# Forming the pixel variance and the first tokens of a tokenizer on ScalarE and GpSimd in place of VectorE

## The chip, the cores and the metric

The kernel runs on the 8 cores of one Trainium2 chip. Each core works on 16 of the 128 images by itself; the cores exchange nothing. The metric is the device time in microseconds (us) of the slowest core. TensorE (PE) multiplies matrices and writes its results into PSUM, which has eight banks of 128 partitions by 512 float32 words in this kernel. VectorE (DVE), ScalarE (ACT) and GpSimd (POOL) work element by element; SyncE (SP) issues the transfers.

## The reference, cut to what matters

The input holds 128 images with 64 channels and 64 x 64 pixels. The first layer, the tokenizer, turns each image into 256 tokens of 64 channels, one for each patch of 4 x 4 pixels:

```python
reduce_feats = x.mean((3, 5))                      # mean of each patch, per channel
unf = ...                                          # the 16 pixels of each patch
q  = _ln(reduce_feats, ln_q_w, ln_q_b) @ Wq.T      # layer norm over the 64 channels
kv = _ln(unf, ln_kv_w, ln_kv_b) @ Wkv.T            # layer norm of each pixel over the 64 channels
attn = softmax(q * scale @ k over the 16 pixels)   # 8 heads
return reduce_feats + aggre @ proj_w.T + proj_b
```

`_ln` takes the mean and the variance over the channels. Two more layers follow: a linear attention over the 256 tokens of an image, and a block with causal attention and eight experts. The change touches the tokenizer alone.

## The kernel before, in words

**Stages.** The kernel has four stages: a (the tokenizer), b (the linear attention), c (the causal attention) and d (the experts). Every engine runs its own program; inside a block, `take_turns` merges the programs of the stages in an order written out by hand (`first_schedule`, `second_schedule`). The first block holds all of stage a and the beginning of stage b, whose turns come among the last steps of a. Then come a barrier of all engines and the second block with the rest of b, c and d. An engine works through its program strictly in order; between engines there are only counting semaphores. An operation waits until a named count is reached (`wait_ge`) and raises its own count when it ends (`then_inc`).

**The tokenizer.** It treats a pair of images at a time, t = 0 to 7 (`PAIRS`), with the channels of both on the 128 partitions, and the pixels of a pair in eight chunks of 512, p = 0 to 7 (`CHUNKS`). A step t does, in eight turns p, the keys and products of pair t, the preparation of pair t + 1 (statistics and q), and the values and the softmax of pairs t - 1 and t - 2 (`value_turn`). There are ten steps, and something before and behind them.

- Mean and variance of each pixel: TensorE forms the mean over the channels (`mean_statistics`, turn 4, into the bank pMU) and the mean of the squares (`square_statistics`, turn 6, into pEX) from the pixels and from squares that ScalarE made (`squares`). ScalarE squares the mean (`mean_squares`, MSQ). VectorE subtracts (`pixel_var`, L642, turn 7, in front of the product of that turn) into VAR. ScalarE clamps at zero (`variance_guard`, L401, SDP), and later takes logarithm and exponential (`pixel_log` L362, `pixel_rstd` L377).
- q: TensorE takes the mean of the patch sums (`q_mean`, turn 1), VectorE subtracts it (`q_centre`, L635, CEN), ScalarE squares (`q_squares`, L348, CSQ), TensorE forms the variance (`q_var`, turn 3), ScalarE takes logarithm and exponential (`q_log` L355, `q_rsd` L369), GpSimd multiplies (`q_norm`, L267), ScalarE applies scale and bias (`q_affine`, L383), TensorE projects (`q_project`, turn 7), ScalarE copies (`q_copy`, L389).
- Keys and values: TensorE (`keys_values`, L554 and L558), two banks for each. VectorE multiplies keys by q (`products`, L650), values by softmax weights (`values`, L658), and adds over each patch (`value_sums`, L666).
- Softmax: TensorE sums the products (`logits`, L537, turn 1), VectorE scales and takes the maximum (L680, L682), GpSimd subtracts it (`shift`, L273), ScalarE exponentiates (L415), VectorE sums (L687), GpSimd applies the rest (L281, L288), TensorE spreads the weights over the partitions (`spread_weights`, L576), ScalarE copies them out of PSUM (`copy_weights`, L407).
- Token sums: patch sums of pairs 0 and 1 come from VectorE (`first_sums`, L700), of the others from GpSimd in four levels (L244, L250, L258, L261), into a ring of five tiles SUM.
- Output: TensorE projects the gathered values of pair t - 3 in turn 0 (`project`, L482, into the upper half of the bank pM). VectorE adds bias and patch sums (`h1_sum`, L672, end of turn 0) and writes the tile h1 that stage b reads. `q_mean` waits for it (`h1_ready`), as it stands in front of the next use of that bank. The eighth and last `h1_sum` is the last operation of the tokenizer, and the last projection that stage b does in the first block (L1039) waits for all eight.

`spread_weights` and `square_statistics` wait for `var_ready`, since they write into pEX.

Of the kernel before, what the change touches and what calls it, by code (L numbers as in the profile page):

```python
# [86 lines left out]
def tiles_of(nc, ctx, stage):  # L87


    def tile(name, shape, dt=F32):  # L90
# [9 lines left out]
           "wt_ready h1_ready").split()  # L100
# [4 lines left out]
def tokenize_phase(nc, functions, ctx, sem, S, banks, early_tiles, x, wpack, cpack, h1):  # L105
# [126 lines left out]
    def gpsimd(pool):  # L232
# [29 lines left out]

        def q_norm(t):

            pool.wait_ge(S["rsq_ready"], t + 1)
            wait(pool, "xa_ready", t)
            nc.gpsimd.tensor_tensor(XN[:], CEN[:], RSQ[:], ALU.mult).then_inc(S["xn_ready"], 1)  # L267
# [23 lines left out]
        def step(t):  # L291
            for p in range(CHUNKS):
                if p == 0 and has(t + 1) and t + 1 >= DVE_SUMS:
                    rows_in_fours(t + 1, 1)
                    columns_in_fours(t + 1)
                if p == 2 and has(t - 1):
                    shift(t - 1)
# [19 lines left out]
        for t in range(0, PAIRS + 2):  # L317
            yield from step(t)

    def scalar(act, prepare_next):  # L320
# [75 lines left out]

        def variance_guard(t):
# [29 lines left out]
        variance_guard(0)  # L427

        def step(t):
            for p in range(CHUNKS):  # L430
                tv, j = value_turn(t, p)
                if p % 2 == 0 and has(tv):
                    copy_weights(tv, j)
                    copy_weights(tv, j + 1)
                if p == 0 and has(t + 1):
# [6 lines left out]
                if p == 2 and has(t - 1):  # L442
                    exponent(t - 1)
                if p == 3:
# [14 lines left out]
                if p == 7 and has(t + 1):  # L459
                    q_copy(t + 1)  # L460
                    variance_guard(t + 1)
# [3 lines left out]
        for t in range(0, PAIRS + 2):  # L465
            yield from step(t)

    def tensor(pe, prepare_next):
# [16 lines left out]
        def q_mean(t):  # L485
# [6 lines left out]
            wait(pe, "h1_ready", t - 3)  # L492
# [30 lines left out]
        def square_statistics(t):  # L523

            pe.wait_ge(S["xsq_ready"], 4 * t + 4)
            wait(pe, "var_ready", t)
# [38 lines left out]
        def spread_weights(t, m):  # L565
# [5 lines left out]
            if m > 0:  # L571
                wait(pe, "var_ready", min(t + 3, PAIRS))
# [49 lines left out]
    def vector(dve, prepare_next):  # L622
# [14 lines left out]
        def pixel_var(t):  # L637

            dve.wait_ge(S["stats_ready"], t + 1)
            dve.wait_ge(S["msq_ready"], t + 1)  # L640
            wait(dve, "sdp_ready", t)
            nc.vector.tensor_tensor(VAR[:], pEX[:], MSQ[:], ALU.subtract).then_inc(S["var_ready"], 1)  # L642

# [24 lines left out]

        def h1_sum(t):

            dve.wait_ge(S["pj_mm"], t + 1)
            nc.vector.scalar_tensor_tensor(h1[:, NPATCH * t:NPATCH * (t + 1)], pM[:, 256:512], proj_bias16[:], SUM[t % 5][:],  # L672
                                           ALU.add, ALU.add).then_inc(S["h1_ready"], 1)
# [37 lines left out]
        pixel_var(0)  # L711
# [3 lines left out]
        def step(t):  # L715
            for p in range(CHUNKS):
# [3 lines left out]
                if p == 7 and has(t + 1):  # L720
                    pixel_var(t + 1)
# [11 lines left out]
                if p == 0 and has(t - 3):  # L733
                    h1_sum(t - 3)
# [5 lines left out]
        h1_sum(PAIRS - 1)  # L740
# [1774 lines left out]
```

## Time and profile before

| | us |
|---|---|
| median of 3 runs | 559.57 |
| lowest and highest | 558.8 and 560.59 |
| profiled execution, whole | 560.53 |
| profiled execution, span of its slowest core | 558.7 |
| spans of the eight cores | 553.4 to 558.7 |
| busy: PE, DVE, ACT, POOL | 475.4, 384.3, 294.2, 275.6 |

The span is the time from the first to the last instruction of a core in the profile; the whole time has a little more around it. A busy time is the sum of an engine's own work, whatever it is hidden behind. In the rows below a number at the start of a line is the start of the instruction in us from the start of the span, the next is its duration, and what stands in square brackets is the time that the engine sat idle before it and who released it. "a_" is the prefix of the tokenizer's tiles, "bank" is a PSUM bank. An engine can begin an operation a little before its last one has ended, so starts can lie closer together than durations.

### The profile page before, as it was taken

The numbers are of one execution on the slowest core, as the hardware profiler recorded it, in microseconds if no ns is written. First come the engines' busy times: TensorE is split into PE (matmuls) and PEld (weight loads), VectorE is DVE, ScalarE is ACT, GpSimd is POOL, SyncE is SP. The second block draws the span as 40 slices with busy tenths as digits, with TensorE's granted clock in tenths as the row PEclk, the third lists the DMA queues.
The fourth block names the chain that finished last, engine by engine and source line by source line (L and its number), as shares of the span: only waits on it lengthen the run. The fifth ranks groups of instructions, "written<-read, shape, count | busy, mean of one in ns | idle before, by whom it ended". The sixth has DMA issues, their size and how long they took to land. (4 is left out here: it accounts for less than half of the span.)

```text
span 558.7 us, 11269 instructions; the slowest of 8 cores (553.4 to 558.7 us)
## 1 busy us (share of the span) xinstructions
PE 475.4 (85%) x4076; PEld 283.9 (51%) x4076; DVE 384.3 (69%) x728; ACT 294.2 (53%) x692; POOL 275.6 (49%) x255
## 2 busy tenths in 40 slices
PE   1789999999989677865997999998758889999997
PEld 1344555555444335643866778776423334444443
DVE  2555899999999695887487595976455575545453
ACT  3366666756643434742467576586634434444342
POOL 0047677568221223783345364656454464666551
PEclk9999999999999795857699999999876999999999
DMA  8980042140000002001201011039200627767600
GB/s 226 337 279 2 2 152 80 74 152 1 3 1 2 1 2 82 11 0 39 77 19 22 2 39 39 23 69 202 42 0 0 126 44 134 145 152 144 125 19 21
DMA packets 17943, 40.39 MB, mean 72 GB/s; under 512 B 6880, under 2 KB 7136, under 8 KB 16864
## 3 DMA queue, kind: packets, MB, share of 16 engines
q1 hardware_dynamic: 17888, 39.67, 28.1%
q8 instruction: 33, 0.54, 0.4%
q14 instruction: 22, 0.18, 0.1%
HBM read 34.29 MB, written 1.18 MB: 63 GB/s over the span
## 5 line engine op out<-in xcount | busy, mean ns | idle before, releaser
L2165 PE MATMUL bank<-h,d_wsb 64*128 64x512 f32 x176 | 91.6, 646 | 14.5 <-DVE d_hidden L2223 10.7
L2122 ACT ACTIVATE d_silu<-bank 128x512 f32<-128x512 f32 x88 | 52.3, 597 | 79.5 <-PE bank L2166 70.8
L1323 POOL TENSOR_TENSOR c_pr<-c_pr,c_rsum 128x512 f32<-128x512 f32 x48 | 50.3, 1049 | 61.3 <-DVE c_rsum L1764 61.0
L1436 ACT ACTIVATE c_pr<-bank,c_mx 128x128 f32<-128x128 f32 (+1 forms) x128 | 52.5, 428 | 44.5 <-DVE c_mx L1757 44.4
L2166 PE MATMUL bank<-d_gate_slots,d_wsb 64*128 64x512 f32 x128 | 67.4, 647 | 0.0
L2223 DVE TENSOR_TENSOR d_more_hidden<-d_silu,bank 128x512 f32<-128x512 f32 x56 | 38.2, 685 | 35.7 <-ACT d_silu L2122 35.3
L407 ACT ACTIVATE a_wbc<-bank 128x512 f32<-128x512 f32 x64 | 34.7, 594 | 40.6 <-PE bank L576 40.6
L2165 PEld LDWEIGHTS bank<-h,d_wsb 64*128 64x128 f32 x176 | 30.5, 195 | 49.2 <-DVE d_hidden L2223 20.6
L650 DVE TENSOR_TENSOR a_prod<-bank,a_q 128x512 f32<-128x512 f32 x64 | 43.8, 685 | 13.9 <-PE bank L554 13.3
L1757 DVE TENSOR_REDUCE c_mx<-bank 128x2 f32<-128x512 f32 (+1 forms) x48 | 32.5, 681 | 22.7 <-PE bank L1537 14.2
L2100 POOL TENSOR_TENSOR d_gate_slots<-h,d_gate_slots 128x512 f32<-128x512 f32 x32 | 40.9, 1290 | 10.9 <-DMA d_gate_slots<-gate_lines 10.9
L658 DVE TENSOR_TENSOR a_vw<-bank,a_wbc 128x512 f32<-128x512 f32 x64 | 43.3, 676 | 3.4 <-PE bank L558 2.5
L2223 DVE TENSOR_TENSOR d_hidden<-d_silu,bank 128x512 f32<-128x512 f32 x32 | 21.9, 686 | 31.7 <-ACT d_silu L2122 31.7
L666 DVE TENSOR_REDUCE a_ag<-a_vw 128x32 f32<-128x512 f32 x64 | 43.2, 676 | 0.0
L2091 POOL TENSOR_TENSOR d_more_hidden<-d_more_hidden,d_gate_slots 128x512 f32<-128x512 f32 x18 | 22.7, 1275 | 41.0 <-DVE d_more_hidden L2223 40.9
L576 PE MATMUL bank<-a_wt,a_csb 64*64 64x512 f32 x256 | 42.4, 600 | 0.0
L1551 PE MATMUL bank<-c_csb,c_pr 128*128 128x128 f32 x192 | 30.2, 281 | 9.8 <-ACT c_pts L1444 4.6
L558 PE MATMUL bank<-a_x,a_w_value 64*64 64x256 f32 x256 | 33.6, 390 | 1.4 <-DVE a_vw L658 1.4
L554 PE MATMUL bank<-a_x,a_w_key 64*64 64x256 f32 x256 | 32.1, 379 | 2.7 <-DVE a_vw L658 2.7
L1537 PE MATMUL bank<-c_kr,c_qh 128*128 128x256 f32 x128 | 32.8, 379 | 0.0
L558 PE MATMUL bank<-a_early,a_w_value 64*64 64x256 f32 x256 | 32.6, 382 | 0.0
L273 POOL TENSOR_TENSOR a_ls<-a_lg,a_mx 128x512 f32<-128x512 f32 x8 | 8.5, 1058 | 48.8 <-DVE a_mx L682 48.8
(240 smaller groups left out, 1175.8 us busy)
## 6 DMA issues: line engine op xcount, KB each, us to landing
a_x<-in_x SPq DMA_DIRECT2D x4, 2048.0 KB, 13.2
d_gate_slots<-gate_lines SPq DMA_DIRECT2D x16, 512.0 KB, 8.9
a_early<-in_x SPq DMA_DIRECT2D x3, 2048.0 KB, 27.7
d_gate_slots<-gate_lines SPq DMA_DIRECT2D x16, 252.0 KB
a_early<-in_x SPq DMA_DIRECT2D x4, 512.0 KB, 10.4
c_qh<-c_qc SPq DMA_DIRECT2D x16, 128.0 KB, 2.3
h<-c_ft SPq DMA_DIRECT2D x16, 128.0 KB, 2.7
d_gate_slots<-gate_lines SPq DMA_DIRECT2D x8, 168.0 KB
```

Source lines behind the costliest of these rows:

```text
L558: last_v = nc.tensor.matmul(pV[j % 2][out_rows, o], w_value[rows, out_rows], patch_row(X[tv % BUFFERS][rows], 2 * g + r), start=True, stop ...
L576: last = nc.tensor.matmul(dst[out_rows, :], csb[rows, a:a + 64], WT[t % 2][rows, :], start=True, stop=True)
L650: nc.vector.tensor_tensor(by_patch(products_of(CHUNKS * t + p)), by_patch(pK[p % 2][:]), over_pixels(Q[t % 2][:, 32 * p:32 * p + 32]), ALU ...
L658: nc.vector.tensor_tensor(VW[j % 2][:], pV[j % 2][:], WBC[j % 4][:], ALU.mult).then_inc(S["vw_ready"], 1)
L666: nc.vector.tensor_reduce(AG[t % 2][:, 32 * g:32 * g + 32], by_patch(VW[j % 2][:]), AX.X, ALU.add).then_inc(S["ag_ready"], 1)
L1323: nc.gpsimd.tensor_tensor(p, p, each(RSUM[n % 4][:, 0:segments], 512 // segments), ALU.mult).then_inc(S["probs_ready"], 1)
L1436: last = nc.scalar.activation(PR[n % 4][:, o], pS[n % 3][:, o], ACT.Exp, bias=MX[n % 3][:, b:b + 1], accum_out=SUM[n % 4][:, b:b + 1])
L2100: nc.gpsimd.tensor_tensor(gates, F2[u][:], gates, ALU.mult).then_inc(S["xg_ready"], 1)
L2122: nc.scalar.activation(SG[k][:], pH1[own(t, n)][:], ACT.Silu).then_inc(S["silu_ready"], 1)
L2165: nc.tensor.matmul(pH1[own(t, n)][:], wsb[gate_rows, cols], F2[u][gate_rows, :], start=True, stop=True)
L2166: last = nc.tensor.matmul(pH3[third(t, n)][:], wsb[up_rows, cols], gated[up_rows, :], start=True, stop=True)
L2223: nc.vector.tensor_tensor(HG[(UNITS * t + n) % RING][:], SG[g % 2][:], pH3[third(t, n)][:], ALU.mult).then_inc(S["hh_ready"], 1)
```

## The change

Each of the two VectorE operations is split into a ScalarE copy from PSUM and a GpSimd operation on SBUF.

- Variance: ScalarE copies pEX into VAR (`copy_squares`, turn 7 for the next pair, in front of `q_copy`), and GpSimd subtracts MSQ from VAR in place (`variance`, turn 1 of the next step). The clamp `variance_guard` moves from turn 7, behind `q_copy`, to turn 2 of the next step, in front of `q_log`.
- Tokens: ScalarE adds the bias to the projection and writes h1 (`h1_copy`, turn 0, in front of `squares`), and GpSimd adds the patch sums in place (`h1_sum`, turn 1, behind `variance`). The last pair's two operations stand at the ends of their programs.
- TensorE's waits on `var_ready` become waits on `var_copied`, and that of `q_mean` on `h1_ready` becomes one on `h1_copied`.
- For the first pair, the copy stands behind `q_copy(0)`, and VectorE's `pixel_var(0)` between its four parts of `first_sums(1, ...)` is gone.

```diff
+        def variance(t):
+            pool.wait_ge(S["var_copied"], t + 1)
+            pool.wait_ge(S["msq_ready"], t + 1)
+            nc.gpsimd.tensor_tensor(VAR[:], VAR[:], MSQ[:], ALU.subtract).then_inc(S["var_ready"], 1)
+
+        def h1_sum(t):
+            pool.wait_ge(S["h1_copied"], t + 1)
+            rows = h1[:, NPATCH * t:NPATCH * (t + 1)]
+            nc.gpsimd.tensor_tensor(rows, rows, SUM[t % 5][:], ALU.add).then_inc(S["h1_ready"], 1)
...
+                if p == 1:
+                    if has(t):
+                        variance(t)
+                    if has(t - 3):
+                        h1_sum(t - 3)
...
+        def copy_squares(t):
+            act.wait_ge(S["stats_ready"], t + 1)
+            wait(act, "sdp_ready", t)
+            nc.scalar.activation(VAR[:], pEX[:], ACT.Copy).then_inc(S["var_copied"], 1)
+
+        def h1_copy(t):
+            act.wait_ge(S["pj_mm"], t + 1)
+            nc.scalar.activation(h1[:, NPATCH * t:NPATCH * (t + 1)], pM[:, 256:512], ACT.Identity,
+                                 bias=proj_bias16[:]).then_inc(S["h1_copied"], 1)
...
-        variance_guard(0)
+        copy_squares(0)
...
+                if p == 0 and has(t - 3):
+                    h1_copy(t - 3)
...
+                if p == 2 and has(t):
+                    variance_guard(t)
...
                 if p == 7 and has(t + 1):
+                    copy_squares(t + 1)
                     q_copy(t + 1)
-                    variance_guard(t + 1)
...
-            wait(pe, "h1_ready", t - 3)
+            wait(pe, "h1_copied", t - 3)
...
-            wait(pe, "var_ready", t)
+            wait(pe, "var_copied", t)
...
-                wait(pe, "var_ready", min(t + 3, PAIRS))
+                wait(pe, "var_copied", min(t + 3, PAIRS))
...
-        pixel_var(0)
...
-                if p == 7 and has(t + 1):
-                    pixel_var(t + 1)
...
-                if p == 0 and has(t - 3):
-                    h1_sum(t - 3)
```

The definitions of VectorE's `pixel_var` and `h1_sum` go, GpSimd's and ScalarE's programs end with `h1_sum(PAIRS - 1)` and `h1_copy(PAIRS - 1)`, and two semaphores are added.

## Rows read from the trace of the kernel before

**Rows 1.** The page's first line.

```profile
span 558.7 us, 11269 instructions; the slowest of 8 cores (553.4 to 558.7 us)
```

**Rows 2.** Busy time by stretch: us, PE, PEld, DVE, ACT, POOL, PEclk, DMA share, GB/s.

```profile
60.00:90.00 30.00, 27.93 (x390) 15.31 (x386) 28.58 (x51) 21.19 (x37) 18.50 (x18) 1.00 0.21 72
...
210.00:240.00 30.00, 24.04 (x136) 20.04 (x134) 21.15 (x58) 18.18 (x46) 17.60 (x19) 0.67 0.15 43
```

**Rows 3.** Timeline of DVE, steps 1 to 3.

```profile
58.95 0.69 DVE L650 TENSOR_TENSOR a_prod<-bank,a_q 128x512 f32<-128x512 f32 x1 [0.74 <-PE bank L554]
...
66.30 0.41 DVE L635 TENSOR_TENSOR a_cen<-a_sum,bank 128x256 f32<-128x256 f32 x1
...
78.05 0.69 DVE L650 TENSOR_TENSOR a_prod<-bank,a_q 128x512 f32<-128x512 f32 x1 [0.74 <-PE bank L554]
...
81.64 0.47 DVE L672 SCALAR_TENSOR_TENSOR h<-bank,a_proj_bias,a_sum 128x256 f32<-128x256 f32 x1
...
85.73 0.41 DVE L635 TENSOR_TENSOR a_cen<-a_sum,bank 128x256 f32<-128x256 f32 x1
...
96.05 0.69 DVE L642 TENSOR_TENSOR a_var<-bank,a_msq 128x512 f32<-128x512 f32 x1 [0.44 <-PE bank L510]
```

**Rows 4.** Timeline of PE, step 3.

```profile
86.65 0.43 PE L482 MATMUL bank<-a_csq,a_csb 64*64 64x256 f32 x2 [0.93 <-ACT a_csq L348]
...
94.06 1.93 PE L510 MATMUL bank<-a_early,a_csb 128*32 128x256 f32 x32 [0.43 <-ACT a_wbc L407]
```

**Rows 5.** Timeline of all engines at the start.

```profile
27.36 0.69 DVE L642 TENSOR_TENSOR a_var<-bank,a_msq 128x512 f32<-128x512 f32 x1 [2.42 <-PE bank L510]
...
30.36 0.65 PE L482 MATMUL bank<-a_sum,a_csb 64*64 64x256 f32 x4 [0.83 <-DVE a_sum L700]
```

**Rows 6.** Timelines of DVE and PE at the end of the tokenizer.

```profile
201.77 0.47 DVE L672 SCALAR_TENSOR_TENSOR h<-bank,a_proj_bias,a_sum 128x256 f32<-128x256 f32 x1
...
206.41 0.69 DVE L658 TENSOR_TENSOR a_vw<-bank,a_wbc 128x512 f32<-128x512 f32 x1
...
207.82 0.69 DVE L658 TENSOR_TENSOR a_vw<-bank,a_wbc 128x512 f32<-128x512 f32 x1
...
210.92 0.48 DVE L672 SCALAR_TENSOR_TENSOR h<-bank,a_proj_bias,a_sum 128x256 f32<-128x256 f32 x1 [1.22 <-PE bank L482]
...
211.51 2.08 PE L1039 MATMUL bank<-bw_w_all,h 64*128 64x256 f32 x8 [0.63 <-issue]
...
217.52 1.09 PE L1048 MATMUL bank<-bw_csb,b_q2n 128*128 128x128 f32 x4 [2.89 <-PEq L2467]
```

**Rows 7.** Timeline of ACT, step 3.

```profile
84.07 1.08 ACT L407 ACTIVATE a_wbc<-bank 128x512 f32<-128x512 f32 x2 [1.21 <-PE bank L576]
...
87.34 0.47 ACT L355 ACTIVATE a_lnq<-bank,a_eps 128x256 f32<-128x256 f32 x1 [0.23 <-PE bank L482]
...
92.83 1.08 ACT L407 ACTIVATE a_wbc<-bank 128x512 f32<-128x512 f32 x2 [1.16 <-PE bank L576]
...
96.62 0.38 ACT L389 ACTIVATE a_q<-bank 128x256 f32<-128x256 f32 x1 [2.21 <-PE bank L482]
```

**Rows 8.** Instructions by line and shape, 60 to 150 us: busy, mean ns, idle before.

```profile
L407 ACT ACTIVATE a_wbc<-bank 128x512 f32<-128x512 f32 x38 | 20.6, 594 | 14.8 <-PE bank L576 14.8
...
L281 POOL TENSOR_TENSOR a_er<-a_ex,a_rstd 128x512 f32<-128x512 f32 x5 | 6.4, 1277 | 4.2 <-ACT a_ex L415 4.2
...
L267 POOL TENSOR_TENSOR a_xn<-a_cen,a_rsq 128x256 f32<-128x256 f32 x5 | 3.7, 749 | 0.0
```

**Rows 9.** Timeline of POOL, steps 1 and 3.

```profile
47.45 1.06 POOL L273 TENSOR_TENSOR a_ls<-a_lg,a_mx 128x512 f32<-128x512 f32 x1 [1.61 <-DVE a_mx L682]
...
85.30 1.06 POOL L273 TENSOR_TENSOR a_ls<-a_lg,a_mx 128x512 f32<-128x512 f32 x1 [4.44 <-DVE a_mx L682]
```

**Rows 10.** Value products by tile (min/median/max ns); one GpSimd piece of the timeline.

```profile
L658 DVE TENSOR_TENSOR a_vw<-bank,a_wbc x64: 628/681/693, 55.7 to 207.8; 128x512 f32<-128x512 f32 x64
...
90.77 5.12 POOL L244 TENSOR_TENSOR a_pool<-a_early 128x512 f32<-128x512 f32 x4
```

More of the change, by code:

```diff
@@ L99 @@
            "var_ready sdp_ready rstd_ready logit_ready max_ready shift_ready exp_ready z_ready rz_ready "
-           "wt_ready h1_ready").split()
+           "wt_ready h1_ready h1_copied var_copied").split()
 VALUE_ORDER = [0, 4, 1, 5, 2, 6, 3, 7]
@@ L318, in gpsimd @@
             yield from step(t)
+        h1_sum(PAIRS - 1)
     def scalar(act, prepare_next):
@@ L466, in scalar @@
             yield from step(t)
+        h1_copy(PAIRS - 1)
     def tensor(pe, prepare_next):
@@ L635, in q_centre @@
             nc.vector.tensor_tensor(CEN[:], SUM[t % 5][:], pM[:, 0:256], ALU.subtract).then_inc(S["cen_ready"], 1)
[L637 to L642, printed above, removed]
         def products(t, p):
@@ L667, in value_sums @@
                                     ALU.add).then_inc(S["ag_ready"], 1)
[L669 to L673, printed above, removed]
         def scaled_logits(t):
@@ L739, in vector @@
             yield from step(t)
-        h1_sum(PAIRS - 1)
     return Stage(sync, gpsimd, scalar, tensor, vector, signals=S)
```

## The prediction

> **What bounds the kernel now.** I read the page's first line, then the busy time by stretch, then the tokenizer's timelines engine by engine, then the waits around its two moved operations. The span is 558.7 us on the slowest core and the cores spread over 5.3 us [rows 1]. The profiled execution took 560.53 us, so 1.83 us lie around the span; the median shown is 559.57, so 0.96 is taken off at the end. The chain that ended last starts at 449 us, in the experts; everything before it is in series with it, because a barrier of all engines at 217 us separates the first block from the second. What counts is how much earlier the barrier comes.
>
> The tokenizer looks bound by VectorE: 28.58 of 30 us, with TensorE at 27.93 [rows 2]. Neither number says which one ends a wait. A step is one image pair in eight chunks p = 0 to 7. VectorE idles at only two places: 0.44 us before the variance (96.05), on TensorE's second statistics, and 0.74 us before the product of the last chunk (78.05), on that chunk's keys [rows 3]. From that product to the centring of q (85.73) it has no gap. TensorE in turn idles 0.93 us until the squares of that centring are there, and then runs on, apart from 0.43 us for ScalarE's weight copies, until the next last-chunk keys [rows 4]. So a step has two halves: from last-chunk product to centring VectorE sets the time, from the q variance (86.65) to the next last-chunk keys TensorE does. An operation taken from VectorE is worth its time only in the first half.
>
> **The change, part by part.**
>
> *Variance off VectorE, steps 0 to 6 (pairs 1 to 7).* It stands in the second half. VectorE issues it over about 0.61 us of its 0.69, and then waits 0.74 us more for the keys [rows 3]. Those keys come from TensorE, behind the second statistics (94.06, 1.93 us) and the q projection, neither of which waits for the variance. Without it the wait before the product becomes 0.44 + 0.61 + 0.74 + about 0.08 = 1.9 us and the product starts when it did. Value: 0. Bounds: 0 and 0.6 us a step.
>
> *First variance (start).* It stands at 27.36 after 2.42 us of idle, in front of the second half of pair 1's sums; TensorE waits 0.83 us for these sums at 30.36 [rows 5]. With it gone the sums run in the idle time, end near 27.3 and TensorE goes on behind the first two key chunks, near 29.5. ScalarE's three squares (next in its queue) end by about 31.6, just ahead of the centring. Value: −0.9 us; bounds 0 and −0.96 (the wait, and the rounding of the modelled matmul ends). What follows in steps 0 and 1 goes from TensorE to TensorE and keeps it.
>
> *Token sum off VectorE, steps 3 to 6.* It stands in the first half (81.64, 0.47 us). Step 2 has no such sum and is the comparison: product to centring is 66.30 − 58.95 = 7.35 us there, and 85.73 − 78.05 = 7.68 with it [rows 3]. So 0.33 a step. TensorE's 0.93 us of idle shrinks to 0.6 and does not run out [rows 4]. 4 × 0.33 = −1.3 us; bounds 0 (another wait takes its place) and −1.9 (its whole duration each).
>
> *Step 7.* No statistics are left for a next pair, and VectorE runs through without a gap: the whole sum counts, −0.35, between 0 and −0.47.
>
> *Steps 8 and 9.* One sum each; the second at 201.77. Without products, one value and its reduction take 207.82 − 206.41 = 1.41 us, of which about 1.2 is work and the rest the next value waiting for the reduction just issued; with a token sum between them the spacing is 1.59, so each saves 0.18 [rows 6]. Two: −0.35; bounds 0 and −0.95.
>
> *Last token sum.* Here the change adds. Now VectorE takes 0.48 us (210.92) and TensorE's last early projection of the linear attention follows at 211.51 [rows 6]; it waits for all eight sums. In its place stand a ScalarE operation of 128x256 out of PSUM and, after it, a GpSimd addition. The first I take at 0.45: the plain copy of q is 0.38, the logarithm with a bias column 0.47 [rows 7]. The second at 0.75, as the 128x256 product a_xn, 0.749 [rows 8]. With a further hand-over of 0.05: 1.25 against 0.48, +0.77. Behind it stands the projection, the scaling, GpSimd's bias and then the barrier, after which TensorE resumes at 217.52 [rows 6]. ScalarE's square root for group 1 now also queues behind the copy, but it ends near 211.6 and its branch only moves by 0.3. Bounds +0.5 and +1.1.
>
> *ScalarE's added work.* A 128x512 copy in chunk 7 (as a_wbc, 0.594 [rows 8]) in front of the q copy: ScalarE idles 2.21 us there until the q projection ends (96.62) [rows 7], and the statistics end at 94.06 + 1.93 = 95.99 [rows 4], so the q copy starts at most 0.05 late. The token copy in chunk 0 delays three squares by 0.4; behind them ScalarE waits 1.21 us for the chunk 2 weights (84.07) [rows 7]. The clamp (0.62) moves from behind the q copy to chunk 2, in front of the q logarithm. There ScalarE is idle only 0.23 us (87.34) and then works without a gap through chunk 5; so logarithms, chunk 4's weight copies and both exponentials go back by about 0.3 us. It then idles 1.16 us before the chunk 6 copies at 92.83 [rows 7]: the delay ends there. VectorE, the user of the chunk 4 copies, has no gap there that they could have ended. Cost 0; if the cover were gone, 0.5 a step.
>
> *GpSimd's added work.* A 128x512 subtraction of two tiles, as a_er, 1.277, and 0.75 for the tokens [rows 8]. They come in chunk 1, behind the pair sums; queued behind them is the softmax shift, and VectorE's softmax sums wait for what follows it. GpSimd has 4.44 us of idle there in steps 3 to 6 against 2.1 of work, but 1.61 against 1.3 in step 1 [rows 9]. Hidden, by 0.2 us at the tightest; the clamp in chunk 2 comes later still.
>
> One rule speaks against this part. Rows first: VectorE's value product took between 628 and 693 ns in all 64 instances [rows 10], although GpSimd was busy for 18.50 of 30 us [rows 2], for instance for 5.12 us in one piece at 90.77 [rows 10]. The Trainium skill (SBUF — State Buffer, "SBUF: two separate sides") says that VectorE and GpSimd take turns, by an exclusive lock, for one pair of SBUF ports, and that the loser stands still for the whole instruction; but only VectorE operations with two SBUF inputs, or in a two-port mode, want that pair. By that rule, the trace agrees: VectorE's products each have one operand in PSUM and its sums have one input, and nothing stretches.
>
> **Sum.** −0.9 − 1.3 − 0.35 − 0.35 + 0.77 = −2.1 us; 558.4 in terms of the profiled execution, and on the median 559.57 − 2.1 = **557.4 us**.
>
> **The rivals.**
>
> *A, the keys come earlier too.* If TensorE's second half depended on VectorE somewhere I read as slack, the seven later variances would pay 0.61 each: −4.3 on top, 553.1 us. For it: VectorE's 95% busy share. Against it: the 0.74 us for which it waits right behind the variance. Chance 0.07.
>
> *B, ScalarE overruns (slower).* One mechanism: the clamp ahead of the q logarithm. Its issue time is 0.5 us, and if the chain logarithm, exponential, normalised q, affine, q projection decided the next step, steps 1 to 7 would lose 0.5 each: +3.6 − 2.1 = +1.5, 561.1 us. The affine is queued behind the chunk 6 copies, for which ScalarE waits 1.16 us, so it decides from a delay of about that much; I count 0.3. Chance 0.1.
>
> *C, the gain is lost later.* After 210 us TensorE's granted clock is 0.67 in the mean [rows 2], a mix of its two levels (1.2 and 2.4 GHz); cores that finish the tokenizer within 2 us of each other finish the first block in another order. A shift by 2 us can be answered by a longer piece at the lower level, and a larger last hand-over works the same way. That gives 558.3 to 560.2, about 559.3. For it: the 5.3 us of spread among cores that do the same work. Against: a shift has no preferred sign. Chance 0.22.
>
> *D, GpSimd slows VectorE.* If VectorE stood still for half of GpSimd's new time in the first halves of steps 1 to 7 (7 × 1.28 + 5 × 0.75 = 12.7 us, half is 6.3): 563.7 us. Rows 10 speak against it. Chance 0.04.
>
> **How the numbers follow.** The forecast has 0.57. All favourable ends together give −0.96 − 1.9 − 0.47 − 0.95 + 0.5 = −3.8, 555.8 us; the other way I let the start and the four steps miss by half, to −1.0: its own range is 555.8 to 558.6. 0.3% (what a measurement of this kernel can tell from no change) is 1.7 us, so faster means below 557.9. Of the forecast's case some 0.8 lies there, 0.45; with A, 0.52. Slower is B and D and 0.01 of C: 0.15. Within: the remaining 0.33. The range that leaves out A, D and the far half of B is 555.2 to 560.7.
>
> **What would show it.** After the change the product of the last chunk should wait some 1.9 us for keys (right: the variance paid nothing); product to centring should be 7.35 us in steps 3 to 6 and the step 0.33 shorter; the first steps should lie 0.9 us earlier by 40 us, and TensorE's wait at 30.4 be gone; the last addition on GpSimd should end 1.2 to 1.3 us after the last token projection; chunk 6's weight copies should still wait for TensorE. The forecast is wrong if that last wait is gone (B), if value products exceed 0.7 us (D), or if the barrier comes 2 us earlier and the end does not (C).

## The result, and the profile after

The changed kernel takes 557.78 us, the median of 8 runs (555.94 to 571.97), against 560.26 us for the kernel before in the same comparison. The ratio is 0.9959, 95% interval 0.994 to 0.9977, or 2.3 us less. The forecast was 2.1 us less. The profiled execution took 558.79 us against 560.53.

Runs in which one die was held at a lower clock are left out of every ratio; the 571.97 us is one of them.

First the page of the changed kernel (first line, busy times, granted clock of TensorE in 40 slices):

```profile
span 556.6 us, 11292 instructions; the slowest of 8 cores (550.1 to 556.6 us)
PE 478.0 (86%) x4076; PEld 284.9 (51%) x4076; DVE 376.7 (68%) x712; ACT 301.8 (54%) x708; POOL 291.2 (52%) x271
PEclk9999999999999886857898999999656999999999
```

VectorE has lost 7.6 us of work, ScalarE has gained 7.6 and GpSimd 15.6, and the end has moved by 2. So the busy times don't give the result; the stretches between two operations that stand in every version do. I cut the first block at operations of VectorE and SyncE and took the median of the eight cores (us):

| stretch | before | after | forecast | measured |
|---|---|---|---|---|
| first keys to the centring of pair 1 | 5.06 | 3.85 | −0.9 | −1.21 |
| steps 1 and 2 (centring to centring) | 33.62 | 33.63 | 0 | 0 |
| steps 3 to 6 | 77.74 | 76.65 | −1.3 | −1.09 |
| centring of pair 7 to the last product | 28.70 | 28.31 | −0.35 | −0.39 |
| last product to the last value sum | 37.10 | 36.06 | −0.35 | −1.04 |
| last value sum to VectorE's last operation | 6.03 | 6.82 | +0.77 | +0.79 |
| from there to the barrier | 1.73 | 1.75 | 0 | 0 |
| first keys to the barrier | 190.00 | 187.07 | −2.1 | −2.93 |

The last line is a median of its own. Behind the barrier lie 338.3 us before and 338.9 after, but this part spreads from 336.1 to 341.2 over the cores before and from 336.1 to 342.7 after.

Timeline of VectorE, core 5 of the changed kernel (start, duration, line, tile, shape, idle time before and its releaser):

```profile
25.74 2.34 DVE L722 TENSOR_REDUCE a_sum<-a_x 128x64 f32<-128x1024 f32 x2
28.00 1.43 DVE L678 TENSOR_TENSOR a_prod<-bank,a_q 128x512 f32<-128x512 f32 x2
30.03 0.69 DVE L678 TENSOR_TENSOR a_prod<-bank,a_q 128x512 f32<-128x512 f32 x1 [0.60 <-PE bank L589]
30.64 0.41 DVE L670 TENSOR_TENSOR a_cen<-a_sum,bank 128x256 f32<-128x256 f32 x1
...
76.03 0.69 DVE L678 TENSOR_TENSOR a_prod<-bank,a_q 128x512 f32<-128x512 f32 x1 [1.88 <-PE bank L589]
...
82.12 0.69 DVE L704 TENSOR_REDUCE a_mx<-a_lg 128x32 f32<-128x512 f32 x1
82.84 0.69 DVE L678 TENSOR_TENSOR a_prod<-bank,a_q 128x512 f32<-128x512 f32 x1
83.44 0.41 DVE L670 TENSOR_TENSOR a_cen<-a_sum,bank 128x256 f32<-128x256 f32 x1
...
95.20 0.69 DVE L678 TENSOR_TENSOR a_prod<-bank,a_q 128x512 f32<-128x512 f32 x1 [1.87 <-PE bank L589]
```

The product of the last chunk (76.03, 95.20) stood behind a wait of 0.74 us [rows 3]; it now stands behind 1.88. The variance's slot has turned into waiting. From that product to the centring it is 83.44 − 76.03 = 7.41 us against 7.68, and from the centring to the next such product 95.20 − 83.44 = 11.76 us, where the kernel before takes 11.75.

Timeline of TensorE, same core:

```profile
26.80 1.89 PE L589 MATMUL bank<-a_early,a_w_key 64*64 64x256 f32 x16
28.52 0.60 PE L517 MATMUL bank<-a_sum,a_csb 64*64 64x256 f32 x4
28.95 1.89 PE L589 MATMUL bank<-a_early,a_w_key 64*64 64x256 f32 x16
...
84.36 0.43 PE L517 MATMUL bank<-a_csq,a_csb 64*64 64x256 f32 x2 [0.71 <-ACT a_csq L366]
...
91.77 1.93 PE L545 MATMUL bank<-a_early,a_csb 128*32 128x256 f32 x32 [0.43 <-ACT a_wbc L437]
...
205.41 1.12 PE L517 MATMUL bank<-a_ag,a_proj 64*64 64x256 f32 x4 [2.94 <-DVE a_ag L694]
...
207.95 2.08 PE L1055 MATMUL bank<-bw_w_all,h 64*128 64x256 f32 x8 [1.42 <-issue]
...
213.97 0.63 PE L1064 MATMUL bank<-bw_csb,b_q2n 128*128 128x128 f32 x4 [2.91 <-PEq L2483]
```

The wait of 0.83 us for the patch sums at the start [rows 5] is gone (28.52). Around it, core 3 of the kernel before has

```profile
27.64 1.89 PE L554 MATMUL bank<-a_early,a_w_key 64*64 64x256 f32 x16
...
30.95 1.94 PE L554 MATMUL bank<-a_early,a_w_key 64*64 64x256 f32 x16
...
32.08 0.69 DVE L650 TENSOR_TENSOR a_prod<-bank,a_q 128x512 f32<-128x512 f32 x1 [0.58 <-PE bank L554]
```

so the product ahead of the centring waits for TensorE's keys in both kernels (0.58 us here, 0.60 at 30.03 after the change). The wait for the squares has shrunk from 0.93 [rows 4] to 0.71 us, the wait for the chunk 6 copies is still 0.43. At the end the early projection (the one that stage b does in the first block) waits 1.42 us behind the last token projection instead of 0.63 [rows 6].

Timeline of ScalarE, same core:

```profile
84.73 0.61 ACT L431 ACTIVATE a_sdp<-a_var 128x512 f32<-128x512 f32 x1
85.25 0.46 ACT L373 ACTIVATE a_lnq<-bank,a_eps 128x256 f32<-128x256 f32 x1
...
90.54 1.08 ACT L437 ACTIVATE a_wbc<-bank 128x512 f32<-128x512 f32 x2 [0.99 <-PE bank L611]
...
93.76 0.60 ACT L419 ACTIVATE a_var<-bank 128x512 f32<-128x512 f32 x1 [1.65 <-PE bank L545]
94.33 0.39 ACT L407 ACTIVATE a_q<-bank 128x256 f32<-128x256 f32 x1
...
206.57 0.48 ACT L424 ACTIVATE h<-bank,a_proj_bias 128x256 f32<-128x256 f32 x1 [4.93 <-PE bank L517]
```

The q logarithm has lost its 0.23 us of idle time to the clamp, and the delay ends, as forecast, in the wait ahead of the chunk 6 copies: 0.99 us in place of 1.16 [rows 7]. The new copy (93.76) fits ahead of the q copy.

Timeline of GpSimd, same core:

```profile
43.77 1.27 POOL L267 TENSOR_TENSOR a_var<-a_var,a_msq 128x512 f32<-128x512 f32 x1
45.40 1.06 POOL L285 TENSOR_TENSOR a_ls<-a_lg,a_mx 128x512 f32<-128x512 f32 x1 [0.36 <-DVE a_mx L704]
...
80.03 0.74 POOL L273 TENSOR_TENSOR h<-h,a_sum 128x256 f32<-128x256 f32 x1
82.89 1.06 POOL L285 TENSOR_TENSOR a_ls<-a_lg,a_mx 128x512 f32<-128x512 f32 x1 [2.12 <-DVE a_mx L704]
...
207.12 0.72 POOL L273 TENSOR_TENSOR h<-h,a_sum 128x256 f32<-128x256 f32 x1 [7.95 <-ACT h L424]
```

The tightest place, the softmax shift of step 1, still waits 0.36 us where it waited 1.61, and 2.12 us in place of 4.44 in step 3 [rows 9]. The value products by tile, min/median/max in ns, are what they were [rows 10]:

```profile
L686 DVE TENSOR_TENSOR a_vw<-bank,a_wbc x64: 627/681/692, 53.7 to 203.5; 128x512 f32<-128x512 f32 x64
```

Two larger things in the table were not forecast: −1.04 us where I had −0.35, and 0.6 us of the gain that the whole time doesn't show. The experiments go after the terms of the sum one by one, and after these two.

### The profile page after: what moved, and what is told of

Same layout as the page of the kernel before. It is cut to its first block and busy times, and to the rows that moved or that the text cites. A ratio compares the mean times of both kernels' runs of the same rounds, so it can differ in the third digit from the quotient of the medians.

```text
span 556.6 us, 11292 instructions; the slowest of 8 cores (550.1 to 556.6 us)
## 1 busy us (share of the span) xinstructions
PE 478.0 (86%) x4076; PEld 284.9 (51%) x4076; DVE 376.7 (68%) x712; ACT 301.8 (54%) x708; POOL 291.2 (52%) x271
## 3 DMA queue, kind: packets, MB, share of 16 engines
HBM read 34.29 MB, written 1.18 MB: 64 GB/s over the span
## 5 line engine op out<-in xcount | busy, mean ns | idle before, releaser
L2181 PE MATMUL bank<-h,d_wsb 64*128 64x512 f32 x176 | 93.3, 657 | 11.8 <-DVE d_hidden L2239 7.9
L1567 PEld LDWEIGHTS bank<-c_csb,c_pr 128*128 128x128 f32 x192 | 23.0, 147 | 17.1 <-POOL c_pr L1339 8.2
```

The source lines that it names most:

```text
L1567: last = nc.tensor.transpose(pPT[n % 2][:, o], PR[n % 4][:, o], c("ident", 128))
L2181: nc.tensor.matmul(pH1[own(t, n)][:], wsb[gate_rows, cols], F2[u][gate_rows, :], start=True, stop=True)
```

## The experiments

The results in one table. "Mean span" is the mean over all cores of the runs that enter the ratio, less that of the kernel before on the same chip. It is steadier than the slowest core, which the time goes by; for most rows it is known to 0.2 or 0.3 us (standard error), for the two rows with a filled wait on the changed kernel to 0.4. "First keys to barrier" is the median of the eight cores in one profiled execution.

| run | median, us | before | ratio [interval] | first keys to barrier | mean span |
|---|---|---|---|---|---|
| variances only | 559.35 | 560.15 | 0.999 [0.9977, 1.0003] | 189.15 | +0.4 |
| first variance only | 561.32 | 560.15 | 1.0014 [0.9994, 1.0034] | 189.51 | +0.9 |
| token sums only | 560.3 | 560.15 | 1.0006 [0.9989, 1.0022] | 189.65 | +0.6 |
| last sum on VectorE | 556.97 | 560.15 | 0.9937 [0.9914, 0.9961] | 186.34 | −3.2 |
| the same again | 556.25 | 560.77 | 0.9924 [0.9907, 0.9941] | 186.34 | −3.7 |
| variance and a second sum | 560.87 | 560.77 | one run | 190.18 | |
| first variance, seven token sums | 556.77 | 560.77 | 0.9935 [0.9916, 0.9955] | 187.01 | −2.6 |
| clamp one turn later | 559.17 | 560.77 | 0.9974 [0.9959, 0.9989] | 188.30 | −1.2 |
| first wait filled | 555.06 | 559.81 | 0.9918 [0.9889, 0.9947] | 184.28 | −4.9 |
| both waits filled | 554.64 | 559.81 | 0.9892 [0.9854, 0.993] | 183.37 | −6.4 |
| changed kernel again | 557.59 | 559.81 | 0.9963 [0.9946, 0.9981] | 187.12 | −2.2 |
| before, both waits filled | 556.81 | 559.64 | 0.995 [0.9934, 0.9966] | 186.31 | −3.4 |

**Each part alone.** Three kernels take parts of the change. The first has all variances on ScalarE and GpSimd, the token sums as before (the core of the edit, against the changed kernel):

```diff
+        def h1_sum(t):
+            dve.wait_ge(S["pj_mm"], t + 1)
+            nc.vector.scalar_tensor_tensor(h1[:, NPATCH * t:NPATCH * (t + 1)], pM[:, 256:512], proj_bias16[:], SUM[t % 5][:],
+                                           ALU.add, ALU.add).then_inc(S["h1_ready"], 1)
...
+                if p == 0 and has(t - 3):
+                    h1_sum(t - 3)
```

> The variance split over ScalarE and GpSimd for all eight pairs, the token sums back on VectorE. Theory (the variance pays at the start alone): the first centring of pair 1 comes some 1.2 us sooner after the first key chunk than in the kernel before, the steps 3 to 6 stay at 19.43 us, the product of the last chunk waits 1.8 to 1.9 us for its keys, the hand-over behind the last value sum stays at 6.03 us. About -1.2 us in all, ratio 0.998. Rival (VectorE is the bound throughout, and the tokens matter little): steps of 19.1 us or less, ratio 0.995.

The second splits pair 0's variance alone and leaves the seven others on VectorE (against the kernel before, whose VectorE forms the others at turn 7 as it did):

```diff
-        variance_guard(0)
+        copy_squares(0)
...
+                if p == 1:
+                    if t == 0:
+                        variance(t)
...
-        pixel_var(0)
```

> Only the variance of pair 0 is split; those of pairs 1 to 7 and all token sums are on VectorE as before. Theory: the same as with all variances split, -1.2 us, every step 19.43 us, because the seven later ones stood in time in which VectorE waits for TensorE. Rival (the later ones pay): slower than the kernel with all variances split by up to 7 x 0.6 = 4.3 us, or by 0.3 us a step if half of it counts.

The third splits the token sums and leaves all variances on VectorE (against the changed kernel):

```diff
-                    copy_squares(t + 1)
                     q_copy(t + 1)
+                    variance_guard(t + 1)
...
+        pixel_var(0)
...
+                if p == 7 and has(t + 1):
+                    pixel_var(t + 1)
```

> Only the token sums are split, all variances on VectorE as before. Theory: start as before, steps 3 to 6 at 19.16 us (-0.27 each), last product of the tokenizer 0.4 us sooner, the stretch from there to the last value sum 0.35 us shorter by the two sums and perhaps 0.6 more by TensorE's clock, and 0.8 us lost behind it: -1.0 us, or -1.6 with the clock; ratio 0.998. Rival (the tokens pay nothing, as TensorE sets the steps): steps of 19.43 us, +0.8 us in all.

The start fell to 3.85 and 3.84 us in the first two and stayed at 5.06 in the third: it is the first variance. Steps 3 to 6 stayed at 77.73 and 77.74 us in the first two. A step that isn't disturbed is 11.75 + 7.68 us (centring to last-chunk product, and on to the next centring) in the kernel before and with the variances off VectorE; it is 11.75 + 7.46 with the token sums off, and 11.75 + 7.41 with both. So a token sum is worth 0.22 us a step, and a variance nothing as long as the sum is there, and 0.05 once it is gone. The second half never moved. Not every core shows such a step: in the third kernel five of eight have one step that is 0.4 to 1.5 us longer, so its steps 3 to 6 take 77.33 us on the median core and 76.83 on the undisturbed ones. What lengthens them is not shown. The last stretches with the token sums off are 28.31 (−0.39) and 6.66 (+0.63). The terms are where the forecast put them.

The barrier comes 0.85, 0.49 and 0.35 us earlier in these three, less than the terms alone would give. In the first two the stretch from the last product to the last value sum, of which nothing was changed, took 37.25 and 37.80 us in place of 37.10; in the third there are the longer steps. None of the three is measurably faster at the end. Their mean spans are even 0.4 to 0.9 us up. That is open, and comes back below.

**The last token sum back on VectorE**, against the changed kernel.

```diff
-        h1_sum(PAIRS - 1)
...
-        h1_copy(PAIRS - 1)
...
+        def last_h1_sum(t):
+
+            dve.wait_ge(S["h1_ready"], t)
+            dve.wait_ge(S["pj_mm"], t + 1)
+            nc.vector.scalar_tensor_tensor(h1[:, NPATCH * t:NPATCH * (t + 1)], pM[:, 256:512], proj_bias16[:], SUM[t % 5][:],
+                                           ALU.add, ALU.add).then_inc(S["h1_ready"], 1)
...
+        last_h1_sum(PAIRS - 1)
```

> The changed kernel, but the token sum of the last pair on VectorE as before. Theory: all as in the changed kernel up to the last value sum; from there to the last operation before the barrier 6.03 us in place of 6.82, so the barrier comes 0.8 us earlier and the time falls by 0.8 us against the changed kernel, ratio to the kernel before 0.9945. Rival (something else ends that stretch, the root on ScalarE or the barrier): no difference from the changed kernel.

> The kernel with only the last token sum back on VectorE once more, on the same chip as the others of this call: ratio to the kernel before 0.993 to 0.996; the stretch from the last product to the last value sum 36.1 us on most cores, in place of 37.1, if the shorter low piece of TensorE's clock belongs to the kernel and not to chance.

The stretch behind the last value sum is 5.94 and 6.10 us in these two runs of one kernel, in place of 6.82; the barrier comes 0.73 us earlier, and the time is 0.9937 and 0.9924 of before. The changed kernel has 0.9959 and, in its repetition, 0.9963; both runs lie below that, by more than the 0.73 us (the mean spans are 1.0 and 1.5 us shorter than in the repetition of the changed kernel); where the rest comes from is not shown. This one operation loses what the handed-over copy and addition cost, and it is the one place where the change makes the chain longer.

**Does VectorE wait for the keys anyway?** In the kernel before, a second reduction of the mean squares follows the variance of pairs 1 to 7 (its result is written over later):

```diff
             nc.vector.tensor_tensor(VAR[:], pEX[:], MSQ[:], ALU.subtract).then_inc(S["var_ready"], 1)
+            if t > 0:
+                nc.vector.tensor_reduce(h1[:, NPATCH * 7 + 32 * (t - 1):NPATCH * 7 + 32 * t], by_patch(MSQ[:]), AX.X, ALU.add)
```

> The kernel before with a second VectorE operation of 0.68 us behind each variance of pairs 1 to 7 (a reduction of the squared means that nobody needs). Theory (the variance stands in time in which VectorE waits for keys): the wait of 0.74 us before the last chunk's product shrinks to about 0.1, the steps 3 to 6 stay at 19.43 us. Rival (VectorE's work counts there): steps of 20.0 us, +0.6 each.

Timeline of VectorE, core 1 of this kernel:

```profile
96.57 0.69 DVE L642 TENSOR_TENSOR a_var<-bank,a_msq 128x512 f32<-128x512 f32 x1 [0.44 <-PE bank L510]
97.18 0.68 DVE L644 TENSOR_REDUCE h<-a_msq 128x32 f32<-128x512 f32 x1
98.00 0.69 DVE L652 TENSOR_TENSOR a_prod<-bank,a_q 128x512 f32<-128x512 f32 x1
```

The added 0.68 us fills the 0.74 us and the product follows with no wait. Four steps still take 77.74 us. VectorE can be given 0.6 us or relieved of 0.6 us here; neither moves the step, and rival A is out. (The kernel with more work was timed once; what counts here is its trace.)

**The least version.** Pair 0's variance and the token sums of pairs 0 to 6, nothing else (against the kernel before):

```diff
+                if p == 1:
+                    if t == 0:
+                        variance(t)
+                    if has(t - 3):
+                        h1_sum(t - 3)
...
-        def h1_sum(t):
+        def last_h1_sum(t):
...
-        pixel_var(0)
```

> Only what pays: the variance of pair 0 and the token sums of pairs 0 to 6 on ScalarE and GpSimd; the variances of pairs 1 to 7 and the last token sum on VectorE. Theory (the seven later variances are free on VectorE): the same as with only the last token sum back, start 3.85 us from the first keys to the centring, four steps in 76.7 to 76.8 us, hand-over 6.03 us, ratio 0.9945. Rival (the seven count through TensorE's clock, which in the kernels with them on VectorE fell for longer before 195 us): 0.6 to 1 us slower than that, ratio 0.996.

556.77 us against 556.25 for the version with all variances split, on the same chip. The undisturbed step is 7.46 in place of 7.41 in its first half, as in the token-sum run; on four of its eight cores one step was 0.4 to 1.2 us longer. So seven of the eight moved variances bring 0.05 us a step where nothing disturbs it. The mean spans of the two kernels lie 1.1 us apart (−2.6 and −3.7), a part of it in the longer steps; whether the seven bring more than these few tenths is open, as the intervals of the two ratios overlap.

**The clamp one turn later.** The changed kernel, with the clamp behind the q logarithm:

```diff
-                if p == 2 and has(t):
-                    variance_guard(t)
...
+                        variance_guard(t)
```

> The changed kernel with the clamp behind the q logarithm in place of ahead of it. Theory (ScalarE's work in the second half is hidden): q logarithm 0.3 us sooner behind its matmul, the steps at 19.16 us all the same, no difference. Rival (ScalarE overruns there): steps shorter by up to 0.06 us, which is what the changed kernel lacks to the 19.10 of a step without token work.

I had meant to show with it that the clamp ahead of the logarithm costs nothing in steps 3 to 6. It costs nothing there on the cores that show an undisturbed stretch (76.65 in both kernels). But steps 1 and 2 grew from 33.63 to 34.29 us, all of it in step 1 and on all cores. The barrier came 1.2 us later than in the changed kernel; the other half of this lies in longer steps on four cores and in the stretch behind the last product (36.44 us in place of 36.06). Timelines of ScalarE and TensorE, core 3 of this kernel:

```profile
32.07 0.42 ACT L366 ACTIVATE a_csq<-a_cen 128x256 f32<-128x256 f32 x1 [0.37 <-DVE a_cen L669]
...
34.89 0.40 ACT L387 ACTIVATE a_rsq<-a_lnq 128x256 f32<-128x256 f32 x1
...
43.78 1.04 PE L571 MATMUL bank<-a_prod,a_csb 128*32 128x512 f32 x8
45.50 0.65 PE L516 MATMUL bank<-a_sum,a_csb 64*64 64x256 f32 x4 [0.67 <-POOL a_sum L261]
```

TensorE waits 0.67 us for the patch sums of pair 2. In step 0 ScalarE's chain from the squares of the centring to the q exponential is 32.07 to 34.89 = 2.82 us with the late clamp, since the exponential now stands behind the clamp and the pixel logarithm while the chain has no slack; it was 2.15 in the changed kernel. GpSimd multiplies q only then, and its patch sums come behind that in one piece of 10 us with no gap. So the mechanism of rival B exists, one engine further on: between steps 0 and 1 GpSimd has nothing to spare, and 0.67 us of ScalarE's delay goes through in full. In steps 3 to 6 the same chain grew by 0.48 us (3.29 to 3.77), and the undisturbed step stayed as it was. My "decides from about 1.16 us" was read from step 3 alone.

**TensorE's clock.** The stretch from the last product to the last value sum fell by 1.04 us, but cut finer, only two pieces of it have lost work: the one with the token sum of step 8 (4.79 to 4.62) and that of step 9 (10.65 to 10.49), 0.33 together. The rest lies in two pieces in which TensorE does early projections and values, between the first two operations on b_qkv (3.10 to 2.86) and between two value products (2.94 to 2.48): 0.7 together. Core 3 of the kernel before, one row of TensorE and then windows (PE, PEld, DVE, ACT, POOL busy, granted clock, DMA share, GB/s):

```profile
187.74 2.08 PE L1039 MATMUL bank<-bw_w_all,h 64*128 64x256 f32 x8 [4.36 <-DVE b_qkv L1156]
...
185.00:190.00 5.00, 2.26 (x10) 1.53 (x12) 2.31 (x6) 2.46 (x5) 1.26 (x1) 0.55 0.00 0
190.00:195.00 5.00, 5.00 (x34) 2.51 (x34) 2.47 (x5) 1.99 (x5) 1.27 (x1) 0.77 0.01 2
```

and of the changed kernel:

```profile
183.36 2.08 PE L1055 MATMUL bank<-bw_w_all,h 64*128 64x256 f32 x8 [4.20 <-DVE b_qkv L1172]
...
180.00:185.00 5.00, 1.64 (x8) 1.26 (x8) 2.72 (x8) 2.42 (x4) 1.26 (x1) 0.81 0.00 0
185.00:190.00 5.00, 5.00 (x37) 2.52 (x36) 2.66 (x5) 2.18 (x5) 1.27 (x1) 0.85 0.00 0
190.00:195.00 5.00, 3.83 (x37) 1.93 (x35) 4.83 (x13) 3.21 (x7) 0.67 (x1) 1.00 0.00 0
```

TensorE had been waiting 4.36 us (4.20 after the change) for bank space ahead of an early projection of stage b, and what follows runs at the lower level (1.2 GHz) for part of the way. The Trainium skill (TensorE: Matmul & The Clock Gate, "What's actually happening") puts it as "the default state is throttled, and activity releases the throttle". If so, work in that wait should give the time back. Two kernels put products there whose results nobody uses, both on top of the version with the last sum on VectorE:

```diff
+            if t == 0 and j == 1:
+                for k in range(8):
+                    nc.tensor.matmul(banks[7][:, 0:256], group(0)[:, 0:128], group(0)[:, 0:256], start=True, stop=True)
```

> The kernel with the last token sum on VectorE, and eight extra 128x128 by 256 matmuls on TensorE, into a part of a bank that nobody reads, in the 4.2 us for which it waits in front of the early projection (some 0.43 us each, 3.4 in all, at the upper level). Theory (the lower level of TensorE's clock between 185 and 190 us is answered to this idle time and costs 0.6 to 1 us behind it): the granted clock stays at 1.00 there, and from the last product to the last value sum it takes 35.2 to 35.6 us in place of 36.05. Rival (the clock falls there whatever TensorE does): 36.1 us or more.

and, in the second of them, six more ahead of the last token projection:

```diff
+            if t == PAIRS - 1:
+                for k in range(6):
+                    nc.tensor.matmul(pM[:, 0:256], c("mean", 128), SUM[0][:], start=True, stop=True)
```

> As the one before, and six more such matmuls in the 2.9 us for which TensorE waits in front of the last token projection. Theory: that projection and the early projection behind it run at the upper level, so from the last value sum to the last operation before the barrier it takes some 5.0 us in place of 6.0. Rival: no change there.

Timeline of TensorE, core 3 of the first, with the filling at 180.44:

```profile
180.44 3.72 PE L1057 MATMUL bank<-h 128*128 128x256 f32 x16
184.71 1.13 PE L1064 MATMUL bank<-bw_w_all,h 64*128 64x256 f32 x8 [0.55 <-DVE b_qkv L1181]
...
204.41 0.65 PE L515 MATMUL bank<-a_ag,a_proj 64*64 64x256 f32 x4 [2.94 <-DVE a_ag L692]
205.76 2.08 PE L1064 MATMUL bank<-bw_w_all,h 64*128 64x256 f32 x8 [0.70 <-issue]
```

and of the second:

```profile
201.29 2.86 PE L616 MATMUL bank<-a_sum,a_csb 128*128 128x256 f32 x12
204.30 0.65 PE L515 MATMUL bank<-a_ag,a_proj 64*64 64x256 f32 x4 [0.15 <-DVE a_ag L695]
205.65 1.13 PE L1067 MATMUL bank<-bw_w_all,h 64*128 64x256 f32 x8 [0.70 <-issue]
```

(A float32 product counts twice behind the "x" of these rows: the eight added ones are x16.) The early projection behind the filled wait takes 1.13 us in place of 2.08 in the kernels before and after. The stretch from the last product to the last value sum falls from 36.06 to 34.48 us (34.46 to 34.49 over the cores), where it had spread over 1.5 us in the kernel before and in the repetition of the changed one. The stretch behind the last value sum is 5.94 and 6.10 us without a filling, 5.63 with the first and 4.69 with both, and with both the granted clock of core 3 is 1.00 from 180 to 215 us. The two kernels take 0.9918 and 0.9892 of the time of before; the second is the fastest of all that ran, but the intervals of the two overlap.

The last kernel is the one before, with both fillings and nothing of the change. It separates work from clock:

> The kernel before with the same fourteen additional products of TensorE (their results unused) as in the run that fills both waits: eight ahead of the early projection of group 0, six ahead of the last token projection. Nothing of the change is in it. It tells what of the change's -1.03 us between the last product and the last value sum is work taken off VectorE and what is TensorE's clock. Theory: 0.34 us are the two token sums and the rest is the clock. Then this stretch lies at 34.48 + 0.34 = 34.8 us on all eight cores (37.1 before), the stretch from the last value sum to the last operation ahead of the barrier at 6.03 - 1.25 = 4.8, the steps stay at 77.74 for four and the start at 5.06, and the barrier comes 3.5 us earlier than before; the whole time falls to about 556.3. Rival 1: part of the -1.03 is VectorE's freed time working through some other wait; then the stretch stays above 35.1 although the granted clock is 1.00 all through. Rival 2: the filling works only with the change's earlier barrier; then the stretch stays at 36 or more with a clock below 1.00. Against the changed kernel with both fillings (4 cores and more agree at 34.48 and 4.69) the difference of the barrier's time should be the change's own worth without its last hand-over: 1.21 + 1.09 + 0.39 + 0.34 = 3.0 us.

Windows of its core 3:

```profile
185.00:190.00 5.00, 4.28 (x27) 2.83 (x27) 3.17 (x7) 3.27 (x6) 1.31 (x2) 1.00 0.00 0
190.00:195.00 5.00, 5.00 (x46) 2.79 (x46) 3.75 (x6) 3.10 (x6) 1.23 (x1) 1.00 0.01 2
```

The clock stays at 1.00 where it was 0.55 and 0.77, and it is 1.00 from 183 to 210 us on all eight cores; the sentence quoted from the Trainium skill agrees with this. Last product to last value sum is 34.80 us on the median core (34.79 to 34.82), against 34.48 with the change: −0.32, the two token sums. The clock had cost 37.10 − 34.80 = 2.30 us before and 36.06 − 34.48 = 1.58 after the change; the difference, 0.72, is the unforecast part. From first keys to the barrier the two kernels with both fillings stand at 186.31 and 183.37 us, 2.94 apart, and the theory's sum was 3.0. Their mean spans are 2.98 us apart, each taken against before on its own chip and known to some 0.4 us: with the clock held up to the barrier, the gain arrives at the end as far as this can tell. That holding it is needed for this is not shown, since the kernel with the last sum on VectorE reached the barrier 3.7 us earlier in both of its runs and has mean spans of −3.7 in one and −3.2 in the other.

**The changed kernel once more**, for the size of what is lost behind the barrier:

> The changed kernel once more, on the same chip as the other two: ratio to the kernel before 0.994 to 0.998; start 3.85 us, four steps in 76.65 us, 6.8 us behind the last value sum, all the same on every core; behind the barrier 336 to 343 us, by core, without order.

0.9963 [0.9946, 0.9981], or 2.1 us, with 187.12 us from first keys to the barrier, so 2.9 earlier. The mean span is 2.2 us shorter, so some 0.7 us would be given back behind the barrier, on average and not only on the slowest core. (The time up to the barrier is from one execution, the mean span from twelve.)

## Why the prediction was right, and where it was not

The time was forecast at 557.4 us and came at 557.78; against the before of the same comparison the change is −2.3 us, for −2.1. The sum held partly because two things that it didn't have went against each other.

- *Variances of pairs 1 to 7, worth 0.* Right but for 0.05 us a step. The wait ahead of the last-chunk product went to 1.88 us (forecast 1.9). The two experiments that took the work off and that doubled it left the step unchanged. The only value is 0.05 us a step, and only beside the token sum: it belongs to the first half of the step, which the forecast said it had no part in.
- *First variance, −0.9 (bounds 0 and −0.96).* It was −1.21. The direction and the place were right, the bound was too tight. I took it from TensorE's recorded wait of 0.83 us. From the first keys to the mean of the patch sums it is 2.72 us before and 1.73 after the change (−1.00 on the median core: the wait, and 0.17 because without a wait the group starts 0.17 us ahead of the recorded end of the keys). From there to the next keys it is 0.60 and 0.43 (−0.17), and from these to the product in front of the centring 1.13 and 1.08 (−0.05). All of it is TensorE's spacing: that product waits 0.58 and 0.60 us for keys in the two kernels, so VectorE's earlier products end nothing here. A gap costs more than the wait that the row shows. The term was mis-sized by 0.3.
- *Token sum of steps 3 to 6, −1.3.* It was −1.09: 0.27 a step in place of 0.33, of which 0.22 is the sum's own. The comparison with step 2 (7.35 us) was too good by 0.06, because step 2 has no token projection on TensorE. With it TensorE is late with the keys of chunk 2: the product at 82.84 follows the maximum at 82.12 by 0.72 us, against 0.61 in the kernel before (where the token sum gave TensorE the time) and 0.65 in step 2. What is late next was there to be worked out, and the forecast only looked at TensorE's larger wait, which stayed open at 0.71.
- *Step 7, −0.35, and steps 8 and 9, −0.35.* −0.39 and, with the clock held, −0.32. Right.
- *Last hand-over, +0.77.* +0.79. The copy took 0.48 (forecast 0.45), the addition 0.72 (0.75). The Trainium skill (ScalarE: Activation LUTs, "What ACT_TABLE_LOAD costs") has it that each operand given as one column of a tile adds about 93 ns; the row of the biased copy agrees, 0.48 against 0.39 for the plain one of the same shape.
- *ScalarE's work, 0.* Right for the steps looked at, with 0.99 us of cover left. That it had the same cover everywhere was wrong, as the later clamp showed: in step 0 the delay would have gone through GpSimd at once. That the changed kernel is on the safe side there is luck, as the forecast didn't look at it: its clamp precedes the logarithm inside a wait that ends at 32.25.
- *GpSimd's work hidden; GpSimd doesn't slow VectorE.* Right: 0.36 us left at the tightest, value products of 627 to 692 ns.
- *Not forecast: the clock in front of the barrier.* −0.7 us. Rival C looked for a change of clock behind 210 us and for a loss; it was at 187 to 195 us and a gain. The row [rows 2] that I used starts at 210, so the stretch that mattered was not looked at.
- *Rival C as such*, a gain lost behind the barrier, did happen in part: about 0.7 of 2.9 us. What sets how much is not shown; single cores with the same program differ by 5 us and more there. That this loss and the clock's gain in front of the barrier nearly cancel is luck, and so is the closeness of the whole time to the forecast.

With the clock steady the terms are −1.21 − 1.09 − 0.39 − 0.32 + 0.79 = −2.2 us, for a forecast of −2.1: the sum was right and its two largest terms were off in opposite directions, 0.3 too little and 0.2 too much.

What stays open: why three kernels that reach the barrier 0.35 to 0.85 us earlier than before end no earlier, while the changed kernel, which reaches it 2.9 earlier, ends 2.2 earlier. Two things were not separated. The time up to the barrier is from one execution of each kernel, and the stretch in front of the barrier in which the clock falls may lie otherwise in the others. Behind the barrier cores with the same program differ by 5 us and more, and no kernel was run with the clock held there.

## What to carry to other kernels

Split a step at the operation that one engine hands to the other and ask of each half which engine ends it: an operation counts only in the half that its engine bounds, whatever its busy share is. To size a removal, compare with a step that lacks the operation, and then check what else that step lacks. Where TensorE stands idle for some microseconds ahead of work on the chain, look at the granted clock behind the gap: here products with unused results in two gaps gave about 3 us, more than the change itself (2.1 to 2.3).

## What the runs showed of the hardware

- Fourteen products whose results are thrown away make the kernel faster: −1.41 us on the last stretch and −2.30 on the one ahead of it in the kernel before, and the spread over the cores of the latter goes from 1.5 us to 0.03. What looked like noise between cores was the granted clock.
- The last token projection (64x256, x4 in the row) took 1.12 us behind 2.94 us of idle time on six of eight cores in the kernel before and in the changed one, and 0.65 us on all eight when products had run up to it. How long TensorE has idled doesn't decide by itself: with the first wait alone filled it took 0.65 us behind the same 2.94 us on seven of eight cores, and on core 3 the early projection behind it was the slow one (2.08 us).
- GpSimd's two-tile subtraction of 128x512 took 1.27 to 1.29 us and slowed none of VectorE's 64 value products, which read one operand from PSUM.
